# 64x64 Toeplitz products, an expert table behind the slots, counts first, single loads of expert numbers

**Trace summary.** One profiled execution on the slowest core, in us unless ns is written; L12 is line 12 of the kernel. 1 busy time (PEld: TensorE's weight loads), 2 busy tenths in 40 slices (PEclk: granted clock), 3 DMA queues, 4 the chain that ended last, 5 costly groups with the idle time before them and its releaser, 6 DMA issues.

```text
span 1050.8 us, 27114 instructions
## 1 busy us (share of the span) xinstructions
PE 910.5 (87%) x8357; PEld 784.0 (75%) x8358; DVE 676.4 (64%) x1721; ACT 393.0 (37%) x760; POOL 468.3 (45%) x404
## 2 busy tenths in 40 slices
PE   6997759917444899999999999999999999999994
PEld 4765549917322788888888888888888888888884
DVE  8997443799699565656666565655556464655552
ACT  1115886639410443434334342323323232323320
POOL 6655440000001265655656555554545555554543
PEclk9999989957555899999999999999999999999997
DMA  8950000084650455555655554444444434444432
GB/s 233 204 110 1 1 1 3 2 285 137 194 125 5 98 128 120 121 125 111 133 118 127 119 120 85 72 77 76 69 81 68 80 67 78 72 71 81 68 64 31
DMA packets 128337, 98.80 MB, mean 94 GB/s; under 512 B 84026, under 2 KB 116289, under 8 KB 128161
## 3 DMA queue, kind: packets, MB, share of 16 engines
q0 software_dynamic: 26448, 39.21, 22.3%
q1 hardware_dynamic: 78140, 43.30, 16.3%
q10 hardware_dynamic: 23704, 15.72, 5.2%
HBM read 48.92 MB, written 32.49 MB: 77 GB/s over the span
## 4 chain that ended last, share of the span: by engine, by line
PE 70%; DVE 18%; issue 4%; POOL 4%; ACT 2%; DMA 1%; DVEq 0%; POOLq 0%; SPq 0%; ACTq 0%
PE PS L1257 11%; PE PS L1259 11%; PE PS L1258 11%; PE PS L1274 10%; PE PS L1272 10%; PE PS L1273 10%; PE PS L1188 3%; POOL std_all L391 1%; PE PS L1135 1%; DVE stats_all L826 1%; DVE arena L984 1%; DVE arena L797 1%; DVE arena L981 1%; POOL ring_arena L405 1%; ACT arena L557 1%
## 5 line engine op out<-in xcount | busy, mean ns | idle before, releaser
L608 ACT ACTIVATE arena<-PS,b_sb 128x256 f32<-128x256 f32 x512 | 214.9, 471 | 436.2 <-PE PS L1259 425.3
L443 POOL DMA_INDIRECT out_rows<-arena,sid x128 | 240.6, 1879 | 285.3 <-DVE arena L1073 252.9
L1257 PE MATMUL PS<-arena 128*128 128x256 f16 x1024 | 280.3, 274 | 31.5 <-DMA arena<-arena 18.4
L1258 PE MATMUL PS<-arena 128*128 128x256 f16 x1024 | 280.0, 273 | 0.0
L1259 PE MATMUL PS<-arena 128*128 128x256 f16 x1024 | 280.0, 273 | 0.0
L1272 PE MATMUL PS<-arena 128*128 x1024 | 279.1, 273 | 0.0
L1273 PE MATMUL PS<-arena 128*128 x1024 | 279.1, 273 | 0.0
L1274 PE MATMUL PS<-arena 128*128 x1024 | 279.1, 273 | 0.0
L429 POOL DMA_INDIRECT arena<-rows,sid x128 | 140.6, 1099 | 222.7 <-DVEq L1021 181.0
L1065 DVE SCALAR_TENSOR_TENSOR arena<-PS,arena 128x512 f32<-128x512 f32 x64 | 44.3, 692 | 243.5 <-issue 229.5
L1052 DVE TENSOR_TENSOR arena<-arena 128x512 f16<-128x512 f32 x256 | 177.3, 693 | 8.8
(11 more groups left out here) (220 smaller groups left out, 946.2 us busy)
## 6 DMA issues: line engine op xcount, KB each, us to landing
ring_arena<-in_wts SPq DMA_DIRECT2D x28, 512.0 KB, 3.7
out_rows<-arena ACTq DMA_DIRECT2D x1, 7296.0 KB, 23.6
arena<-in_xP SPq DMA_DIRECT2D x18, 384.0 KB, 9.9
rows<-arena ACTq DMA_DIRECT2D x1, 3840.0 KB, 13.3
rows<-arena ACTq DMA_DIRECT2D x1, 2304.0 KB, 8.7
arena<-in_wts SPq DMA_DIRECT2D x4, 512.0 KB, 5.5
arena<-rows,sid POOLq DMA_INDIRECT x128, 2.8
arena<-arena SPq DMA_TRANSPOSE x128
```

Of the source, the lines that this page charges most:

```text
L443: pool.indirect_dma_start(out, bass.IndirectOffsetOnAxis(ap=sid[:, c:c + 1], axis=0), ys[k % 2][:, D * u:D * (u + 1)], None, compute_op=AL ...
L608: nc.scalar.activation(hg[q][:, 256 * c:256 * (c + 1)], bank(2 + q, 256, 256 * c), ACT.Gelu, bias=b1_sb[:, bass.ds(e * FCH + (2 * q + c), 1)],
L1257: t.matmul(dst, hi, xhi[s][:, 256 * c:256 * (c + 1)], start=c == 0, stop=False)
L1258: t.matmul(dst, hi, xlo[s][:, 256 * c:256 * (c + 1)], start=False, stop=False)
```

**Starting point.**

| | us |
|---|---|
| median of 3 runs | 1054.96 |
| lowest, highest | 1051.91, 1055.54 |
| the profiled execution's own time | 1052.84 |
| its span in the trace | 1050.8 |
| TensorE busy | 910.5 (87%) |
| VectorE busy | 676.4 (64%) |
| ScalarE busy | 393.0 (37%) |
| GpSimd busy | 468.3 (45%) |

**Computes.**

```python
# S4 kernel: spectrum k_f (256 channels x 33 frequencies) -> 64 taps
k_f = r[:1, :1] - r[:1, 1:] * r[1:, :1] / (1 + r[1:, 1:])
k_f = k_f * 2 / (1 + omega)
k = jnp.fft.irfft(k_f, n=L, axis=-1)[..., :L]
...
residual = x * D
out = irfft(rfft(xc, n=2 * L) * rfft(k, n=2 * L), n=2 * L)[..., :L]   # causal convolution
out = silu(transpose(out) + residual)
h = h + out
...
# mixture of experts on layernorm(h): 8 experts, top 2, hidden size 1024
gate = softmax(flat_x @ w_gate.T)
topk_scores, topk_idx = top_k(gate, 2)
cw = (one_hot(topk_idx, 8) * topk_scores[..., None]).sum(axis=1)
y = gelu(flat_x @ W1[e] + b1[e]) @ W2[e] + b2[e]
out = einsum('ted,te->td', y, cw)
```

**Patch.** The Toeplitz products take only their own half's 64 rows and 64 columns, twice, from a basis that stands in both halves and is zero where the lag is negative; the mask and its scale drop out, and the term of D is folded into the spectrum. In the routing the counts product comes first with a signal of its own, softmax's sum and division stand behind the selection, and the table of experts is made behind the slots, with the signal `table_ready`. TensorE loads its expert numbers one at a time. The spans are summed with one operation fewer.

```diff
-                for u in range(2):
-                    tt = 2 * n + u
-                    last = nc.scalar.activation(Tz[:, :, tt], bank(6 + n % 2, D, D * u), ACT.Copy, scale=keep_sb[:, tt:tt + 1])
-                last.then_inc(S["toep_ready"], 1)
+                nc.scalar.activation(Tz[:, :, 2 * n:2 * n + 2], bank(6 + n % 2).rearrange("p (t h) -> p h t", t=2), ACT.Copy)\
+                    .then_inc(S["toep_ready"], 1)
...
-            act.wait_ge(S["slots_ready"], 1)
+            act.wait_ge(S["table_ready"], 1)
...
-            v.memset(KF, 0.0).then_inc(S["kf_zero"], 1)
...
-            dve.wait_ge(S["kf_zero"], 1)
-            q.add(v.tensor_tensor(KF[:, :, 0:M], s00r, zr, sub))
-            q.add(v.tensor_tensor(KF[:, :, M:2 * M], s00i, zi, sub))
-            q(v.tensor_copy(KF[:, :, 2 * M:KROWS], prm_sb[:, :, PRM - 1:PRM]))
+            dhalf = prm_sb[:, :, PRM - 1:PRM].broadcast_to((P, 2, M))
+            q.add(v.scalar_tensor_tensor(out=s00r, in0=dhalf, scalar=0.5, in1=s00r, op0=mul, op1=add))
+            q(v.tensor_tensor(KF[:, :, M:L], s00i[:, :, 1:M - 1], zi[:, :, 1:M - 1], sub))
+            q(v.tensor_tensor(KF[:, :, 0:M], s00r, zr, sub))
+            q(v.tensor_copy(KF[:, :, L:2 * L], KF[:, :, 0:L]))
...
             dve.wait_ge(S["exp_out"], 1)
-            g(v.tensor_reduce(sm, j3(g_ex), AX.X, ALU.add))
-            g(v.reciprocal(sm, sm))
-            g(v.tensor_tensor(j3(g_ex), j3(g_ex), per_tile(sm), ALU.mult))
...
             dve.sem_inc(S["sel_ready"], 1)
+            g(v.tensor_reduce(sm, j3(g_ex), AX.X, ALU.add))
+            g(v.reciprocal(sm, sm))
+            g(v.tensor_tensor(j3(g_ex), j3(g_ex), per_tile(sm), ALU.mult))
...
             dve.sem_inc(S["order_ready"], 1)
+            dve.wait_ge(S["ranks_done"], 2)
...
             for b in range(BATCHES):
                 hots(b)
+            for n in range(SPANS):
+                dve.wait_ge(S["hot_used"], min(SPAN // BATCH * (n + 1), BATCHES))
+                if n == 0:
+                    g(v.tensor_copy(spans[0], bank(2, P)))
+                    continue
+                g.add(v.tensor_tensor(spans[n - 1], spans[n - 1], bank(2 + n, P), ALU.add))
+                g(v.tensor_scalar(spans[n], bank(2 + n, P), 0.0, float(SPAN * P * n), ALU.is_gt, ALU.mult))
+                g(v.tensor_tensor(spans[n], spans[n], spans[n - 1], ALU.add))
...
+            dve.sem_inc(S["slots_ready"], 1)
 
             g(v.tensor_tensor(m64, inner(rank), outer(iota_sb[:, :]), ALU.is_le))
...
             g(v.tensor_copy(t_expi[:, :], t_exp[:, :]))
...
-            for n in range(SPANS):
-                dve.wait_ge(S["hot_used"], min(SPAN // BATCH * (n + 1), BATCHES))
-                g(v.tensor_scalar(spans[n], bank(2 + n, P), 0.0, float(SPAN * P * n), ALU.is_gt, ALU.mult))
-                g(v.tensor_tensor(spans[n], spans[n], bank(2 + n, P), ALU.add))
-                if n:
-                    g(v.tensor_tensor(spans[n], spans[n], spans[n - 1], ALU.add))
...
-            dve.sem_inc(S["slots_ready"], 1)
+            dve.sem_inc(S["table_ready"], 1)
...
-                    last = t.matmul(PS[:, o:o + D], basis_sb[:, L - 1 - tt:3 * L - 1 - tt], kfT,
-                                    start=True, stop=True)
+                    for q in (0, 64):
+                        last = t.matmul(PS[q:q + 64, o:o + D], basis_sb[q:q + 64, L - 1 - tt:2 * L - 1 - tt], kfT[q:q + 64, :],
+                                        start=True, stop=True)
...
-            t.matmul(bank(0, GE), tri[:, :], selS, start=True, stop=True)
             t.matmul(bank(1, GE), ones[:, :], selS, start=True, stop=True).then_inc(S["ranks_done"], 1)
+            t.matmul(bank(0, GE), tri[:, :], selS, start=True, stop=True).then_inc(S["ranks_done"], 1)
...
-            pe.wait_ge(S["slots_ready"], 1)
+            pe.wait_ge(S["table_ready"], 1)
 
             pe.wait_ge(S["first_low"], FIRST)
             w1_product(0, 0, experts_of(0, 1)[0], 32, True)
-            def step(k, s, half, e0, e1, first):
-                w1_product(k + 1, 1 - s, e1, 32 * half + 32 * (1 + s), False)
-                w2_product(k, s, e0, None if first else k - 1)
+            def expert(k):
+                return experts_of(k, 1)[0]
+            def steps(k, n, half, first):
+                e = [None] * (n + 1)
+                for m in range(n):
+                    e[m + 1] = expert(k + m + 1)
+                    w1_product(k + m + 1, 1 - m % 2, e[m + 1], 32 * half + 32 * (1 + (m + 1) // 2), False)
+                    if m == 0:
+                        e[0] = expert(k)
+                    w2_product(k + m, m % 2, e[m], None if first else k + m - 1)
...
             with pe.Fori(LATE // 2 + 1, NT // 2 - 1) as i:
-                ex = experts_of(2 * i, 3)
-                step(2 * i, 0, i, ex[0], ex[1], False)
-                step(2 * i + 1, 1, i, ex[1], ex[2], False)
+                steps(2 * i, 2, i, False)
...
-    lag = (L - 1 - np.arange(3 * L - 1)) % L
+    lag = L - 1 - np.arange(2 * L - 1)
...
-    bas = np.concatenate([w[:, None] * np.cos(ph), sn, (lag == 0)[None] * 1.0], 0)
-    keep = np.arange(P)[:, None] % L <= np.arange(L)[None]
+    bas = np.concatenate([w[:, None] * np.cos(ph), sn[1:-1]], 0) * (lag >= 0)
+    arr["basis"] = np.concatenate([bas, bas], 0).astype(f)
```

More of the change, by code:

```diff
@@ L40 @@
 NS, M = 16, L // 2 + 1
-KROWS = 2 * M + 1
 E, HID = 8, 1024
@@ L165, in build @@
         ones = sb("ones", [P, P])
-        basis_sb = B[:, 3840:3840 + 4 * L - 1]
-        keep_sb = basis_sb[:, 3 * L - 1:4 * L - 1]
+        basis_sb = B[:, 3840:3840 + 2 * L - 1]
         P12_sb = sb("P12_sb", [P, D])
@@ L273, in build @@
         names = """const_loaded patch_const_loaded s4_loaded ids_loaded gate_const_loaded
-            patch_done h_patch kf_zero kf_ready kfT_psum kfT_ready toep_done toep_ready s4_step
+            patch_done h_patch kf_ready kfT_psum kfT_ready toep_done toep_ready s4_step
             idx_ready masks_ready e_ready eT_psum eT_ready text_done h_text ln_step xn_ready text_step
@@ L282, in build @@
             w_hi first_low late_low
-            order_ready b2_loaded y_biased gelu_done mm1_done h_hi h_split mm2_done y_done
+            order_ready table_ready b2_loaded y_biased gelu_done mm1_done h_hi h_split mm2_done y_done
             slot_free dve_tick pool_tick var_ready inv_step rstd_ready expo_ready""".split()
@@ L989, in _, with by_tile @@
                 hots(b)
+            def by_tile(a, u):
+                return a.rearrange("p (k u) -> p k u", u=SUB)[:, :, u]
+            for n in range(SPANS):
[6 more added lines that the diff above has]
+                g(v.tensor_tensor(spans[n], spans[n], spans[n - 1], ALU.add))
+            slot_id = spans[-1]
+            for u in range(SUB):
+                g.add(v.tensor_scalar(by_tile(vz, u), by_tile(slot_id, u), 0.0, pad_row[:, u:u + 1], ALU.is_equal, ALU.mult))
+            g.sync()
+            g(v.scalar_tensor_tensor(out=slot_id, in0=slot_id, scalar=1.0, in1=vz, op0=ALU.subtract, op1=ALU.add))
+            g(v.tensor_copy(sid[:, :], slot_id))
+            dve.sem_inc(S["slots_ready"], 1)
             g(v.tensor_tensor(m64, inner(rank), outer(iota_sb[:, :]), ALU.is_le))
@@ L1003, in _ @@
             g(v.tensor_copy(t_expi[:, :], t_exp[:, :]))
-            def by_tile(a, u):
-                return a.rearrange("p (k u) -> p k u", u=SUB)[:, :, u]
-            for n in range(SPANS):
-                dve.wait_ge(S["hot_used"], min(SPAN // BATCH * (n + 1), BATCHES))
-                g(v.tensor_scalar(spans[n], bank(2 + n, P), 0.0, float(SPAN * P * n), ALU.is_gt, ALU.mult))
-                g(v.tensor_tensor(spans[n], spans[n], bank(2 + n, P), ALU.add))
-                if n:
-                    g(v.tensor_tensor(spans[n], spans[n], spans[n - 1], ALU.add))
[L1015 to L1020, removed]
-            dve.sem_inc(S["slots_ready"], 1)
+            dve.sem_inc(S["table_ready"], 1)
             for n in range(FIRST):
@@ L1275, in w2_product @@
                 last.then_inc(S["mm2_done"], 1)
-            pe.wait_ge(S["slots_ready"], 1)
+            pe.wait_ge(S["table_ready"], 1)
             pe.wait_ge(S["first_low"], FIRST)
             w1_product(0, 0, experts_of(0, 1)[0], 32, True)
-            def step(k, s, half, e0, e1, first):
-                w1_product(k + 1, 1 - s, e1, 32 * half + 32 * (1 + s), False)
-                w2_product(k, s, e0, None if first else k - 1)
-            ex = experts_of(0, 3)
-            step(0, 0, 0, ex[0], ex[1], True)
-            step(1, 1, 0, ex[1], ex[2], True)
+            def expert(k):
[8 more added lines that the diff above has]
+                    w2_product(k + m, m % 2, e[m], None if first else k + m - 1)
+            steps(0, 2, 0, True)
             with pe.Fori(1, LATE // 2 + 1) as i:
                 pe.wait_ge(S["late_low"], 2 * i - 1)
-                ex = experts_of(2 * i, 3)
-                step(2 * i, 0, i, ex[0], ex[1], False)
```

(14 more changed lines are left out.)

**Effect.** Change in run time: -2.3%.

The kernel after the change takes 1029.07 us (median of 4 runs, 1028.42 to 1029.28), against 1053.43 us before (4 runs, 1050.7 to 1055.54): a ratio of 0.9769, 95% interval 0.9751 to 0.9787. The span of the trace went from 1050.8 to 1027.5 us, 23.3 us less.

A forecast was written before the change was run, and what follows sets the result against it. Nothing was taken to bound the kernel throughout: VectorE sets the routing, TensorE the expert products. 1055.0 - 7.9 (routing) - 4 (expert loop) + 0.3 gave about 1043.5 us; expected 1044 us, range 1037 to 1051.

The forecast's parts named there:

- The expert loop: At each of 30 turns, one load replaces three; loads are some third of the 13.1 us pause, 4 us gained.
- The separate loads: In the expert loop, the other expert numbers load between products, where the trace shows no pause for such loads outside it.
- the other side: Slower case: Toeplitz halves take turns, some 9 us; separate expert loads stop TensorE 0.2 us each, 13 us: 1069 us; chance 0.04.
- The routing up to the slots: Routing ahead of the slots: counts' wait gone 2.8 us, table moved 5.4 us, spans 0.3 us.
- the counts' wait: In the routing, softmax work fills VectorE's 2.78 us wait and the counts product comes first: 2.8 us gained.
- the table: In the routing, the table of experts moves behind the slots, which thus come 5.4 us earlier.
- the spans: In the routing, one operation fewer on the spans gives 0.3 us.
- The first expert product: Behind the slots it waits for table and low halves, 10.0 us and two short waits against 9.6: about 0.6 us back.
- The net of the routing: From routing through first expert product: net gain 7.9 us after about 0.6 us comes back.
- The Toeplitz products: In the text stage and convolution, the two 64x64 halves run side by side; the stage keeps its time within 0.3 us.
- The start: Text stage ahead of the convolution: keeps its time, give or take 0.3 us, with GpSimd's statistics setting the pace.

**Why the prediction was wrong.**

The main cause of the measured outcome is the expert loop. The kernel before loaded three expert numbers in one place in each of 30 turns, and TensorE stood still for 0.6 us there on average, 18.0 us in all; the change loads them one by one at three places, and no pause is left. The records of TensorE's sequencer show why: at the head of a late turn it is 1.83 us ahead of the products; the end of the turn and the grouped load took it 2.39 us, which uses up the lead and more, and with one single load they take 1.33 to 1.39 us, which fits inside it. From the first expert product to the head of the last W2 product it took 685.9 us before and 667.3 after. With the single loads alone in the kernel before, the time fell from 1053.5 to 1036.4 us; with only the grouped load put back into the kernel after, it rose from 1029.1 to 1047.9 us.

Point by point:

- The expert loop. The prediction held that the loads are about a third of the pause, so that 4 us would be gained, and called this the least certain term. This is the step that failed: 18.6 us were gained, as the whole pause went. Two things were wrong in it. The pause was taken as a sum of shares, of which the rest would stay with the turn of the loop. But it is only what exceeds the sequencer's lead: the end of the turn with its branch still takes 0.50 us, and costs nothing once the loads beside it take 1.0 us less. And the pause was read as 13.1 us from the waits; by start times it was 18.0 us, as the wait leaves out the 0.16 us by which the record of a product (0.27 us) outlasts the distance to the next (0.11 us).
- The separate loads. The prediction said that, between products, they stop nothing. That holds for one at a time: no pause is left in the kernel after. Its price for the other side, 0.2 us for each, was met nowhere in the changed kernel, but the danger was real: three single loads in a row took 1061.7 us, more than the kernel before. The ground given, that the trace shows no pause for a group of three outside the loop, was weak. That load stands behind the first 48 products, where the sequencer was 1.94 us ahead and took 1.95 us, so it was only just hidden; a group of three at the same place inside the loop found a lead of 1.47 us and left 0.54 us of pause in each turn. The first 18 or so of those 48 products ran at a granted clock of 0.50, the 1.2 GHz level, 0.21 us apart, which may be why the lead was larger; that was not tried.
- The routing up to the slots. Foreseen were 2.8 us from the counts' wait, 5.4 from the table and 0.3 from the spans, 8.5 in all. From the first product of the convolution to the slots it took 179.0 us before (157.5 to 336.5) and 170.5 after (159.1 to 329.6): 8.5 us less. The sum is right, its parts less so: counted from the convolution's first product, the copy of the counts started 2.3 us earlier, not 2.8, and from that copy to the slots it took 6.2 us less (48.9 to 42.7), not 5.7. That the two errors cancel is luck.
- The first expert product. Foreseen was 0.6 us given back behind the slots, measured 2.0: it follows the slots by 11.65 us, where it was 9.6. The table took 5.66 us there instead of 5.4, and 1.10 us passed between the last low half and the product. In that time the sequencer makes the first load of an expert number, 0.50 us, and its register work, with no product in front to hide behind. Before, the same load ran at 341.4 us, inside the wait for the transposes that ended at 346.1. The prediction had put it at nothing. The net of the routing was 6.5 us, not 7.9.
- The Toeplitz products. The prediction took the two halves to run side by side. They do: the last 16 records of the 64x64 form took 1.88 us, 0.12 each, where 8 of the 128x128 form took 1.73 us, 0.22 each, so that two halves cost little more than one whole; and the convolution, foreseen to keep its time, took 35.62 us after 35.63. The Trainium skill, "TensorEngine Tiling (Array Packing)", Key Properties, says that different tiles can load weights and multiply in parallel; the trace agrees. ScalarE's copies fell from 64 of 682 ns to 32 of 610 ns, and were not on the path.
- The start. Foreseen was no change within 0.3 us, measured 1.6 us later. VectorE reaches the text stage 0.2 us later. The rest is argued from the two traces and was not tried by itself: with shorter Toeplitz work TensorE waited up to 7.4 us in one piece for GpSimd where it had waited 3.6, its granted clock from 93 to 98.5 us was 0.50, the 1.2 GHz level, where it had been 0.69, and the first transposes and projection behind that wait took 3.47 us instead of 2.36. The last Toeplitz products and the projection behind them give 0.35 us more.

Without the expert loop the estimate of the rest was 7.6 us (7.9 less 0.3) and the kernel with the grouped load put back gained 5.6. So the other terms erred by 2 us together, and the loop by 15, which alone puts the time below the stated range.

**What to carry to other kernels.**

When an engine shows a short pause with no releaser at regular places, look for values that its sequencer reads from memory there, and spread these reads one by one between long runs of queued work; here each alone cost nothing and three together 0.55 to 1.06 us a turn, 17 to 33 us in all. Such a pause is not a sum of shares: compare the sequencer's time at that place with its lead over the engine, and only the excess is lost. Measure such a pause by the start times of neighbouring instructions, not by the idle time in the wait view, where records overlap. And a read in front of the first product of a stage has nothing to hide behind; it could stand ahead of the last wait, which no run here tried.

**What the runs showed of the hardware.**

A read of a number into TensorE's registers is dearer than its load. The load took 0.30 us for one number (median of 96; 0.50 for the first), 0.55 for two and 0.77 for three, and with the register work and the assertion a third single load in a row added 0.78 us to the pause of a turn (0.28 to 1.06), a third number in a group 0.49 us (0.06 to 0.55). The Trainium skill, "DMA: Bandwidth & Descriptors", Latency and other measured facts, gives a floor of about 600 ns for a `tensor_load`. The trace does not agree: its TENSOR_LOAD records of one number lie at half of that, and the measurement decides.

The sequencer's lead was 1.83 us at the heads of late turns, 1.47 us between the first W1 and the first W2 product of a turn and 1.94 us behind the first 48 products. As an estimate, 1.83 us is 17 products at 0.11 us, or 34 instructions with the weight load of each. The Trainium skill, "Advanced Engine Details and Errata", Engine Queue Depths, gives TensorE a queue of 64 instructions. No run here shows whether the queue or the sequencer's own pace sets the lead, and this stays open.
